# Cross-attention on eight cores: value products and sums of a unit of four heads in one block

## The edit

The four parts of a unit, its PV and its PVhi become one block behind the "TS" and the turn of the second head after the unit. Units 0 to 5 had their parts at that head and the next three; unit 6 had them over the last three heads, and its low part behind the last head. The last unit was one block already. No instruction is added or removed.

```diff
-    parts = {HPF * (u + 1) + 1 + i: [(u, i)] for u in range(UNITS - 2) for i in range(len(PV_PARTS))}
-    parts.update({HEADS - 3: [(UNITS - 2, 0)], HEADS - 2: [(UNITS - 2, 1), (UNITS - 2, 2)], HEADS - 1: [(UNITS - 2, 3)]})
+    whole_units = {HPF * (u + 1) + 1: u for u in range(UNITS - 1)}
 ...
         s += [("PVlo", u) for u in last_parts]
         fill(2 if h < -1 else 4)
-        now = parts.get(h, [])
-        last_parts = [u for u, i in now if i == len(PV_PARTS) - 1]
-        s += [("PVc", u, i) for u, i in now if i > 0] + [("PV", u) for u in last_parts]
+        last_parts = [whole_units[h]] if h in whole_units else []
         turn = [("NT", (h + LEAD) // HPF - 1)] if (h + LEAD) % HPF == 0 and 0 < h + LEAD <= HEADS else []
         if h < 0:
             s += turn
         else:
             s.append(("TS", h))
             s += turn
-        s += [("PVc", u, i) for u, i in now if i == 0]
-        s += [("PVhi", u) for u in last_parts] + back.get(h, []) + later.get(h, [])
+        for u in last_parts:
+            s += [("PVc", u, i) for i in range(len(PV_PARTS))] + [("PV", u), ("PVhi", u)]
+        s += back.get(h, []) + later.get(h, [])
 ...
-    s += [("PVlo", u - 1), ("PVc", u, 0), ("PVc", u, 1), ("PVc", u, 2), ("PVc", u, 3), ("PV", u), ("PVhi", u),
+    s += [("PVc", u, 0), ("PVc", u, 1), ("PVc", u, 2), ("PVc", u, 3), ("PV", u), ("PVhi", u),
           ("PVlo", u), ("cproj", 2), ("cproj", 3)]
```

## The program it belongs to

```python
q_c = _ln(x) @ W_qc + b_qc
kv_c = _ln(context) @ W_kvc + b_kvc
k_c, v_c = jnp.split(kv_c, 2, axis=-1)
q_c = q_c.reshape(B, N, NH, hd).transpose(0, 2, 1, 3)
k_c = k_c.reshape(B, S, NH, hd).transpose(0, 2, 1, 3)
v_c = v_c.reshape(B, S, NH, hd).transpose(0, 2, 1, 3)
c_attn_w = jax.nn.softmax(jnp.einsum('bhqd,bhsd->bhqs', q_c, k_c) * scale, axis=-1)
c_attn_out = jnp.einsum('bhqs,bhsd->bhqd', c_attn_w, v_c)
c_attn_out = c_attn_out.transpose(0, 2, 1, 3).reshape(B, N, H)
c_attn_out = c_attn_out @ W_cproj + b_cproj
x = x + c_attn_out
```

## The kernel as it stood

| what | value |
|---|---|
| measured time, median of 3 (lowest, highest) | 322.21 us (320.67, 322.87) |
| span of the profiled execution, slowest core (core 5) | 321.9 us |
| spans of the eight cores | 314.7 to 321.9 us |
| busy: PE, PEld, DVE, ACT, POOL | 84%, 74%, 56%, 38%, 31% |
| PE of L751 ("TS"): count, mean, between 184 and 262 us | 120, 408 ns (98*128) |
| PE of L726 ("M"): count, mean, same stretch | 32, 540 ns |
| PE of L770 (value products): 16 in a row, 8 in a row at half clock | 0.90 us, 0.56 us |
| ACT of L955 (exponentials): mean | 421 ns |
| POOL of L1296 and L1298 (tile sums): mean | 834 ns, 525 ns |
| DVE of L1168 (row maxima): mean | 912 ns |
| granted TensorE clock, 190 to 250 us | 0.50 |

### Profiler output for the unedited kernel

How to read it: one execution, slowest core, us unless ns; L and a number is a source line. 1 busy time by engine, 2 the same in 40 slices (tenths; PEclk the granted TensorE clock), 3 DMA queues, 4 the chain that set the end, 5 groups by cost and what they waited for, 6 DMA issues and landing times.

```text
span 321.9 us, 5380 instructions; the slowest of 8 cores (314.7 to 321.9 us)
## 1 busy us (share of the span) xinstructions
PE 271.6 (84%) x2090; PEld 236.9 (74%) x2090; DVE 179.2 (56%) x373; ACT 121.1 (38%) x257; POOL 98.5 (31%) x102
## 2 busy tenths in 40 slices
PE   0089999996397999999599999999999962799993
PEld 0077778885296998899498677777789851799993
DVE  3575453669787357533445645344452368577745
ACT  1061756260343133322115432233364251487731
POOL 0050020559341000000004744345374374236600
PEclk9999999999579599999879955555555596599999
DMA  7999974000356885139527977571330168300001
GB/s 185 287 364 340 330 239 172 6 1 0 81 132 156 186 193 141 37 105 209 127 92 229 257 148 149 168 179 48 131 133 0 14 249 264 130 0 2 1 2 51
DMA packets 15823, 44.57 MB, mean 138 GB/s; under 512 B 1966, under 2 KB 5166, under 8 KB 14006
## 3 DMA queue, kind: packets, MB, share of 16 engines
q1 hardware_dynamic: 15798, 44.23, 47.8%
HBM read 37.05 MB, written 7.14 MB: 137 GB/s over the span
## 4 chain that ended last, share of the span: by engine, by line
PE 67%; DVE 15%; DMA 9%; ACT 3%; issue 3%; SPq 2%; DVEq 0%; ACTq 0%
PE bank L751 11%; PE bank L770 5%; DMA mod_raw<-in_w_chunks_dram 5%; PE bank L726 5%; PE bank L290 4%; DVE top L1115 4%; PE bank L841 3%; PE bank L571 3%; DMA scratch_k_parts<-k_lo 3%; PE bank L572 3%; PE bank L573 3%; PE bank L281 2%; PE bank L585 2%; PE bank L586 2%; PE bank L587 2%
## 5 line engine op out<-in xcount | busy, mean ns | idle before, releaser
L1296 POOL TENSOR_TENSOR sums<-probs 128x300 f32<-128x300 f32 x32 | 26.6, 832 | 113.3 <-ACT probs L955 112.1
L1168 DVE TENSOR_REDUCE neg_top<-bank 100x1 f32<-100x724 f32 x32 | 28.9, 910 | 29.6 <-PE bank L726 29.5
L955 ACT ACTIVATE probs<-bank 128x300 f32<-128x300 f32 x64 | 26.0, 420 | 49.5 <-PE bank L751 46.2
L751 PEld LDWEIGHTS bank<-q_stack,k_stack 98*128 98x128 f32 x192 | 36.2, 276 | 6.8 <-issue 5.1
L751 PE MATMUL bank<-q_stack,k_stack 98*128 98x100 f32 x192 | 39.3, 362 | 0.7 <-DMA q_stack<-nt_lo 0.7
L1271 POOL TENSOR_TENSOR mlp_lo<-mlp_raw,mlp_hi 128x512 fp32r<-128x512 f32 x18 | 23.3, 1323 | 18.0 <-ACT mlp_hi L866 18.0
L726 PE MATMUL bank<-k_stack,q_stack 96*100 96x362 f32 x64 | 23.4, 457 | 3.7 <-DVE neg_top L1168 3.7
L585 PE MATMUL bank<-c_hi,wk_hi 128*128 128x362 f32 (+1 forms) x64 | 24.9, 389 | 1.8 <-DVE k_lo L1082 1.8
L1082 DVE SCALAR_TENSOR_TENSOR k_lo<-bank,bias,k_hi 128x362 fp32r<-128x362 f32 (+1 forms) x16 | 9.5, 593 | 29.6 <-ACT k_hi L893 29.6
L586 PE MATMUL bank<-c_lo,wk_hi 128*128 128x362 f32 (+1 forms) x64 | 23.9, 373 | 0.0
L587 PE MATMUL bank<-c_hi,wk_lo 128*128 128x362 f32 (+1 forms) x64 | 23.6, 369 | 0.0
(11 more groups left out here) (177 smaller groups left out, 664.8 us busy)
## 6 DMA issues: line engine op xcount, KB each, us to landing
k_stack<-scratch_k_parts SPq DMA_DIRECT2D x24, 361.0 KB, 5.8
mlp_raw<-in_w_mlp_dram SPq DMA_DIRECT2D x16, 512.0 KB, 6.4
mod_raw<-in_w_chunks_dram SPq DMA_DIRECT2D x6, 1024.0 KB, 17.9
scratch_k_parts<-k_hi SPq DMA_DIRECT2D x8, 361.0 KB, 6.4
scratch_k_parts<-k_lo SPq DMA_DIRECT2D x8, 361.0 KB, 6.7
c_raw<-in_ctx_dram SPq DMA_DIRECT2D x10, 256.0 KB, 4.8
q_stack<-scratch_q_parts SPq DMA_DIRECT2D x6, 200.0 KB, 5.4
wv_raw<-in_w_chunks_dram SPq DMA_DIRECT2D x1, 1024.0 KB, 12.8
```

The lines of the kernel that those rows point to most:

```text
L751: mm = pe.matmul(bank[0:n, TS_BANK + t // 3, (t % 3) * N:(t % 3 + 1) * N], k_stack[:, head, at_t:at_t + n], q_stack[:, head, cols(bt)], st ...
L1168: dve.tensor_reduce(neg_top[:, h:h + 1], bank[0:N, M_BANKS[h % 2]:M_BANKS[h % 2] + 2, 0:HALF], AX.XY, ALU.max, negate=True).then_inc(sm["n ...
```

## Timing with the edit

Change in run time: -2.7%.

The changed kernel takes 314.2 us (median of 3, lowest 313.71), against 322.21 us before. The ratio is 0.973, interval 0.968 to 0.979, without the run of 328.22 us, in which the cores of one die had a lower mean clock (0.78 to 0.81) than those of the other (0.86 to 0.91).

The account below looks back on a forecast made before the run. TensorE, always busy at clock 0.50, was taken to bound the stage. About 1.1 us a unit over units 1 to 4 (4.4 us) plus 0.2 us for unit 6 gave 322.2 - 4.6 = 317.6 us; predicted 317.8 us, range 315.3 to 321.5.

Parts of the forecast that it names:

- That the stage is bound by TensorE: Between 190 and 250 us TensorE is always busy at clock 0.50, so every stretch shortened comes off the path.
- What one place between the heads costs: A part between a head's score matmul and its transposed scores costs 0.30 us; three places a unit give 0.9 us.
- What joining the parts saves: A unit's 48 joined products take about 2.3 us, against four parts with overlapping ends; counted as 0.3 us.
- That the last units give almost nothing: Unit 5, with no score matmuls between its heads, gains 0; unit 6 gains 0.2 us.
- That the clock stays as it was: Between 190 and 250 us the granted clock is 0.50, and the gains were counted at that clock.
- The feared earlier fall: Denser matmuls make the clock fall some 9 us earlier, at the stage's start: 324 us; slower by over 1%, chance 0.10.
- That TensorE would hardly wait: Unit 0 ends in a 0.71 us wait for maxima; unit 5's transposed scores may wait up to 0.2 us each.

## Review

### Why the forecast had the direction but not the size

The change moves all value products and sums of four heads into one block behind the transposed scores, and the kernel went from 322.2 to 314.2 us. The stage that it touches, from the first transposed scores to the last sums, became 9.8 us shorter on the mean of the cores (85.5 to 75.7 us). I had forecast 4.6 us. The main cause of the measured outcome is double: the order of TensorE's work saves about 4 us at an unchanged clock, and the block brings the granted clock back from 0.50 (1.2 GHz) to 1.00 (2.4 GHz) three to five times in the stage of each core. The latter gives the rest, between 5 and 6 us net of new waits (an estimate, the difference of the two).

**That the stage is bound by TensorE: right.** Before, from the clock's first fall to near the end of the stage, it was busy throughout at 0.50, and shortening its work came off the time.

**What one place between the heads costs: right.** The forecast took 0.30 us for a part between a head's score matmul and its transposed scores (2.07 against 1.77 us for the pair). After the change the pair takes 1.76 us at the same clock. I had put it down to a weight load that hides under the long score matmul; the times agree, but no run here singles that out. The Trainium skill, "TensorE: Matmul & The Clock Gate", section "Step-by-step: what each phase is for", says that the next tile's weights load while the present matmul runs. The trace agrees with that: the six transposed matmuls take 1.09 us behind the score matmul, and 1.25 us behind short products.

**What joining the parts saves: too low.** At the lower clock the four parts took 0.83 + 0.83 + 0.49 + 0.34 + 0.82 = 3.31 us from start to start (the last two are one part, tile 5 and the sums), the block takes 2.82 us: 0.5 us a unit, where I had 0.3. My two terms, 0.9 and 0.3 us, make 1.2 us a unit, which I took as 1.1. Measured from the first product of one unit to that of the next, at a clock of 0.50 throughout, a unit took 11.59 us before (core 5, 186.29 to 197.88 us) and 10.22 us after (core 7, 184.00 to 194.22 us): 1.4 us.

**That the last units give almost nothing: wrong, and it cancelled the error above.** From the products of the sixth unit to those of the seventh, where no score matmul stands between the heads, I had put the change at 0. At 0.50 this stretch became 1.55 us longer (11.03 to 12.58 us), with 1.7 us of waits for exponentials in it. The next one became 0.4 us shorter (8.96 to 8.55 us), where I had 0.2. By these rows the order is worth 4 x 1.37 - 1.55 + 0.41 = 4.3 us, near my 4.6 us by two errors of opposite sign. A variant bears the size out: with the products of the first six units in two portions behind the transposed scores of two heads, in place of one block, the stage took 81.4 us, 4.1 us less than before, at nearly the old clock (0.64).

**That the clock stays as it was: this step failed.** The forecast held the clock of the stage at 0.50, and named a change of it only as a danger, an earlier fall. It rose. On the kernel before, seven of eight cores kept 0.50 from the first fall (180 to 193 us) until near the end of the stage, at 246 us or later. After the change the eight cores show 28 rises in the stage, every one of them within a block or up to 1.2 us behind its end; of the 39 blocks of the first seven units that began at 0.50, 28 had one. The mean clock of the stage went from 0.62 to 0.75. That the long narrow stretch does it, and not the order around it, is shown by the kernel before with the product of the sums made four times over in its first seven units: more work, the old order, a narrow stretch of 3.2 us (at 0.50) in each of these units, and its stage fell to 73.3 us at a clock of 0.90. Pauses of 1.0 us do not do it: the kernel before with such a pause in five units had a stage of 93.2 us at a clock of 0.57. The feared earlier fall did not come: the clock first fell 17.1 us into the stage on the mean, against 17.7 us before.

The sign was there to be read in the trace before. Its only whole block is that of the last unit, and on six of eight cores the clock came back in it or up to 1.5 us behind it (on the other two it had come back shortly before that block). On the core of the page the 48 products start at 254.54 us at 0.50, and behind the block the matmuls with wcproj take 0.27 us where they took 0.41 us before it:

```profile
250.02 0.41 PE L789 MATMUL bank<-ca_hi,wcproj_hi 128*128 128x200 f32 x1
...
254.54 2.23 PE L770 MATMUL bank<-probs,v 128*32 128x100 f32 x48 [0.51 <-ACT probs L955]
256.54 0.81 PE L777 MATMUL bank<-sums,ones 128*32 128x100 f32 x16
...
257.70 0.27 PE L789 MATMUL bank<-ca_hi,wcproj_hi 128*128 128x200 f32 x1
```

I did not look at the clock behind that block. The Trainium skill, "TensorE: Matmul & The Clock Gate", section "What's actually happening", says that the default state is throttled, and activity releases the throttle. The trace agrees in direction: in 28 of 39 cases the clock rose at a block (64 instructions in 2.82 us), and a pause of 1.0 us was followed by a fall. But "busy" in a profile is not enough: before the change two cores had TensorE busy for 61.97 of 62 us, and the clock stayed at 0.50 all the while.

**That TensorE would hardly wait: this failed too, and held the gain back.** The waits of TensorE in the stage grew from 2.5 to 7.9 us on the mean of the cores. The forecast had one of 0.71 us for the DMA of the row of maxima, and up to 0.2 us for each of the back-to-back transposed scores. In the profile after, that DMA costs 3.5 us in three waits. Ahead of the longest, 2.2 us, the heads between the turn and its use (204.9 to 209.8 us) had run at full clock, in too short a time to cover the chain of transpose, split and DMA. The longest wait for exponentials was 1.5 us, where ScalarE took a weight conversion of 1.04 us between the exponentials of heads that no product stands between any more. The last sums waited 1.1 us for GpSimd. The waits seem to cost the clock too: all 30 falls of the changed kernel in the stage had a pause of TensorE of 0.19 to 3.5 us shortly before them or under way, and 15 of the 28 rises were lost again in under 4 us. With the products in three portions, behind the transposed scores of three heads in a row, the waits were 4.9 us, the mean clock was about the same (0.74), and the stage took 74.6 us.

What stays open: how much each rise is worth, as rises, falls and waits are tangled on each core; why some blocks bring the clock back and others, of the same length, do not; whether the column groups of 32 matter, or the number of instructions a microsecond; and whether a pause causes the fall that follows it or only goes with it, as pauses were added but never taken away.

### What to carry to other kernels

When a stage sits at the lower clock although its TensorE is busy throughout, price the change twice: once at the present clock, and once with the clock that a similar stretch elsewhere in the same trace has. Try short products in one long stretch, rather than spread as filler between others. But compare it with shorter portions: here three portions a unit were no worse in the stage than the block, as the clock came back less often and then held for longer. Then look at what was sized for the slow clock (DMA chains, exponentials, tile sums), for there the gain turns into waits.

### What the runs showed of the hardware

- More work made the kernel faster. With 336 added matmul instructions, in longer stretches of narrow products, the stage took 73.3 us in place of 85.5 us, as the mean granted clock went from 0.62 to 0.90.
- A busy TensorE is not enough for the full clock: 62 us in a row with 61.97 us busy ran at 0.50 on two cores of the kernel before.
- Length counted. At 0.50, none of 64 stretches of 32 narrow instructions was followed by a rise in the kernel with two portions, while 28 of 39 blocks of 64 were in the changed kernel.
- At full clock, a short pause was enough to go with a fall: a pause of 1.0 us was followed by the fall to 0.50 on all eight cores, 0.2 to 2.6 us behind its end.
- The eight cores, with the same program, differ in where the clock rises and falls. With three portions the stage took 68.7 us on one core and 80.9 us on another.
